# A four-layer graph network on one core: TensorE loops of one chunk, messages finished in two halves

**Profile.** One profiled execution on the slowest core, in us unless ns is written; L12 is line 12 of the kernel. 1 busy time (PEld: TensorE's weight loads), 2 busy tenths in 40 slices (PEclk: granted clock), 3 DMA queues, 4 the chain that ended last, 5 costly groups with the idle time before them and its releaser, 6 DMA issues. The chain is left out here.

```text
span 27161.2 us, 315919 instructions
## 1 busy us (share of the span) xinstructions
PE 16179.7 (60%) x98805; PEld 12079.2 (44%) x98808; DVE 16979.6 (63%) x40579; ACT 3692.9 (14%) x7407; POOL 19454.9 (72%) x17570
## 2 busy tenths in 40 slices
PE   4200000046666656888854888888888367777773
PEld 3200000035555534666633444444444256666662
DVE  9466666437777734666652666666666457676764
ACT  0000000022222221111101111111111011111110
POOL 0477777667777746777753777777777678888885
PEclk6555555555555556888865888888888678888886
DMA  3111111111111100111120111111111200000002
GB/s 123 46 32 33 32 33 32 26 18 32 31 31 32 31 16 20 24 25 24 25 71 10 20 19 19 19 20 19 19 19 19 68 19 20 21 20 21 20 21 69
DMA packets 1032557, 815.73 MB, mean 30 GB/s; under 512 B 602134, under 2 KB 922910, under 8 KB 1028512
## 3 DMA queue, kind: packets, MB, share of 16 engines
q0 software_dynamic: 561792, 189.30, 5.6%
q1 hardware_dynamic: 366264, 291.81, 4.1%
q10 hardware_dynamic: 104400, 333.49, 3.1%
HBM read 416.39 MB, written 396.80 MB: 30 GB/s over the span
## 5 line engine op out<-in xcount | busy, mean ns | idle before, releaser
L1352 POOL DMA_INDIRECT msgs<-msg_msg,msg_pos x4875 | 6814.5, 1398 | 1566.6 <-issue 1449.1
L873 POOL DMA_INDIRECT gat_got<-table,gat_idx x6250 | 5967.9, 955 | 1909.1 <-issue 1904.8
L1562 POOL DMA_INDIRECT sheaf_got<-table,sheaf_idx x3125 | 3245.9, 1039 | 953.3 <-issue 952.5
L1262 PE MATMUL sheaf_dps<-sheaf_dhotq,sheaf_dleft 128*128 128x392 bf16 x18000 | 3312.7, 342 | 0.7 <-DVE sheaf_dhotq L1247 0.7
L1262 PE MATMUL msg_dps<-msg_dhotq,msg_dleft 128*128 128x392 bf16 x16500 | 3282.7, 354 | 0.0
L1380 DVE TENSOR_TENSOR_SCAN msg_own<-keep_d,msg_own,msg_ex 128x25 f32<-128x25 f32 x6000 | 1091.0, 258 | 2412.1 <-DMA msg_ex<-ex 2412.1
L1403 PE MATMUL msg_fps<-ident,msg_outer 128*128 128x128 f32 x9375 | 1699.7, 332 | 1471.7 <-DVE msg_outer L1389 1471.7
L335 PE MATMUL hist_s_counts<-hist_s_hot_k,hist_s_hot_a 128*98 128x128 bf16 x3125 | 362.8, 313 | 3575.1 <-DVE hist_s_hot_k L288 3575.1
L1176 PE MATMUL place_look_ps<-place_nexts,place_hot_at 98*128 98x128 f32 x5000 | 1629.6, 466 | 1336.1 <-DVE place_same L1084 921.7
L1262 PEld LDWEIGHTS sheaf_dps<-sheaf_dhotq,sheaf_dleft 128*128 128x128 bf16 x18000 | 1818.5, 102 | 1262.0 <-issue 179.4
L1262 PEld LDWEIGHTS msg_dps<-msg_dhotq,msg_dleft 128*128 128x128 bf16 x16500 | 1740.6, 111 | 1136.3 <-issue 316.2
(11 more groups left out here) (465 smaller groups left out, 27670.1 us busy)
## 6 DMA issues: line engine op xcount, KB each, us to landing
gat_got<-table,gat_idx POOLq DMA_INDIRECT x6250
msg_ex<-ex SPq DMA_DIRECT2D x250, 400.0 KB
gat_sums<-gat_acc ACTq DMA_DIRECT2D x125, 675.0 KB, 3.3
msgs<-msg_msg,msg_pos POOLq DMA_INDIRECT x4875
tail_m<-msgs SPq DMA_DIRECT2D x75, 800.0 KB, 6.3
src_sums<-tail_acc ACTq DMA_DIRECT2D x75, 800.0 KB
gat_sums<-gat_acc ACTq DMA_DIRECT2D x125, 425.0 KB, 2.7
ex<-zeros ACTq DMA_DIRECT2D x25, 2000.0 KB
```

Source lines behind the costliest of these rows:

```text
L873: pool.indirect_dma_start(got[b][:, j, :], None, table, bass.IndirectOffsetOnAxis(idx[b][:, j:j + 1], 0)).then_inc(gathered[b], 16)
L1262: last = pe.matmul(self.acc[:, n, 0:self.BQ], left[:, s_, t, :], hot_q[:, t, n * self.BQ:(n + 1) * self.BQ], start=False, stop=False, skip ...
L1352: pool.indirect_dma_start(msgs, bass.IndirectOffsetOnAxis(pos[b][:, j:j + 1], 0), msg[b][:, j, :], None).then_inc(scattered[b], 16)
L1562: pool.indirect_dma_start(got[b][:, j, :], None, table3, bass.IndirectOffsetOnAxis(idx[b][:, j:j + 1], 0)).then_inc(gathered[b], 16)
```

**Old kernel.**

- median of 3 runs: 27099.24 us (27094.47 to 27100.72)
- the profiled execution: 27162.9 us, span 27161.2 us
- busy share of the span: PE 60%, PEld 44%, DVE 63%, ACT 14%, POOL 72%
- mean granted TensorE clock: 0.698 of full
- chain that ended last: the final layer norm on DVE, under 0.1% of the span

**Task.**

```python
x = layernorm(x + L0(x))   # two graph attention layers over E=400000 edges
x = layernorm(x + L1(x))   # m = silu(einsum('ei,ej,ijh->eh', x[dst], attr8, W)) @ lin; summed by src
x = layernorm(x + L2(x))   # sheaf layer: a small network per edge from x[src], x[dst]; summed both ways
x = layernorm(x + L3(x))   # sum over j of (attr16 @ kernel + bias).reshape(16,16)[i,j] * x[dst][j], by src
```

**Patch.**

- PE's loops of `gat2`, `msg1`, `sheaf` and `msg3` now hold one chunk (`run_single`). The buffer is chosen by a register: operands in `hot_a`, `hot_k`, `left` and `hot_q`, now one tile with the buffer as a dimension, are addressed with `bass.ds(r, 1)`. The columns of `DirectSums` go in an inner loop where there is more than one.
- The columns of a chunk are cut into two halves of 13 and 12 columns with four groups each (`halves`). PE has 8 groups instead of 7.
- In `messages`, `outer` is one tile per half instead of one per chunk parity; products, `finish`, `done` and the scatters go by halves, and DVE's order becomes scan(i+1), products of half 0 of i+1, `finish` of half 0 of i, products of half 1 of i+1, `finish` of half 1 of i, `sums.vector` of i. In `msg1` ACT does the exponential of half 0 behind the copy of group 5, and that of half 1 behind the copy of group 1 of the next chunk.
- `own` is stored column by column (`[P, CW, fills]`).
- In `sheaf` ACT copies `cat` by halves into `cat_h` (`hand`), and PE transposes from there.

```diff
+def run_single(eng, total, body):
+    body(0, 0, True)
+    body(1, 1, False)
+    with eng.Fori(1, total // 2) as h:
+        with eng.Fori(0, 2) as r:
+            body(2 * h + r, r, False)
+    if total % 2:
+        body(total - 1, 0, False)
+
+def halves(columns):
+    first = (columns + 1) // 2
+    cut = lambda lo, n: [list(range(lo + n * k // 4, lo + n * (k + 1) // 4)) for k in range(4)]
+    return cut(0, first) + cut(first, columns - first)
...
 # PlaceBySource.tensor
-            def tensor(self, pe, i, b, turn, first):
+            def tensor(self, pe, i, r, first):
+                def hot(tile, t):
+                    return tile[:, bass.ds(r, 1), t, :].rearrange("p b n -> p (b n)")
...
-                        last = pe.matmul(self.next_ps[0:NP, n * NK:(n + 1) * NK], hot_a[:, t, :], hot_k[:, t, :],
+                        last = pe.matmul(self.next_ps[0:NP, n * NK:(n + 1) * NK], hot(self.one_hots.hot_a, t),
+                                         hot(self.one_hots.hot_k, t),
...
 # DirectSums
-            def tensor(self, pe, i, b, t):
-                left, hot_q = self.left[b % self.depth], self.hot_q[b % self.depth]
+            def column(self, pe, i, r, t):
                 pe.wait_ge(self.hot, i * self.cd + t + 1)
+                at = bass.ds(t, 1)
                 for s_ in range(3):
+                    left = self.left[:, bass.ds(r, 1), s_, at, :].rearrange("p b t m -> p (b t m)")
                     for n in range(4):
-                        last = pe.matmul(self.acc[:, n, 0:self.BQ], left[:, s_, t, :],
-                                         hot_q[:, t, n * self.BQ:(n + 1) * self.BQ],
+                        hot_q = self.hot_q[:, bass.ds(r, 1), at, n * self.BQ:(n + 1) * self.BQ].rearrange(...)
+                        last = pe.matmul(self.acc[:, n, 0:self.BQ], left, hot_q, start=False, stop=False,
...
+            def tensor(self, pe, i, r, lo, hi):
+                if hi - lo == 1:
+                    self.column(pe, i, r, lo)
+                elif hi > lo:
+                    with pe.Fori(lo, hi) as t:
+                        self.column(pe, i, r, t)
...
 # messages: POOL
-                        pool.wait_ge(done, i + 1)
+                        pool.wait_ge(done, 2 * i + 1)
                         for j in range(cp):
+                            if j == parts[1][0]:
+                                pool.wait_ge(done, 2 * i + 2)
+                                pool.sem_inc(admitted, 1)
...
 # messages: DVE
-                            last = dve.tensor_tensor_scan(own[b][:, f, :], kp, ex[b][:, :, f], own[1 - b][:, f, CW - 1:CW],
+                            last = dve.tensor_tensor_scan(own[b][:, :, f], kp, ex[b][:, :, f], own[1 - b][:, CW - 1, f:f + 1],
...
+                    def multiply(i, b, turn, first, h):
+                        lo, hi = parts[h]
+                        if not (first and b == 0):
+                            dve.wait_ge(turned, U * i - U // 2 * (1 - h))
+                        mine = own[b][:, lo:hi, 0:D]
...
+                    def both(now, before):
+                        if now:
+                            spread_own(*now)
+                        for h in range(2):
+                            if now:
+                                multiply(*now, h)
+                            if before:
+                                post(*before, h)
+                        if before:
+                            sums.vector(dve, *before, msg[before[1]])
+                    run_turns_woven(dve, NCH, both)
...
 # messages: PE, in the loop over the groups
-                            if not first and g0 <= g < g0 + sums.cd:
-                                sums.tensor(pe, i - 2, b, g - g0)
+                            if not isinstance(i, int) or i > 1:
+                                if g % 2:
+                                    sums.tensor(pe, i - 2, r, g // 2 * sums.cd // 4, (g // 2 + 1) * sums.cd // 4)
...
 # messages: ACT, behind the copies of group g
-                        if exponential:
-                            act.wait_ge(asked, i + 1)
-                            act.activation(work[:, :, :], work[:, :, :], ACT.Exp).then_inc(said, 1)
+                            if exponential and g == 5:
+                                act.wait_ge(asked, 2 * i + 1)
+                                act.activation(work[0][:, :, :], work[0][:, :, :], ACT.Exp).then_inc(said, 1)
+                            if exponential and g == 1 and not (first and b == 0):
+                                act.wait_ge(asked, 2 * i)
+                                act.activation(work[1][:, :, :], work[1][:, :, :], ACT.Exp).then_inc(said, 1)
...
 # sheaf: ACT
+                    def hand(i, b, h):
+                        lo, hi = parts[h]
+                        act.copy(cat_h[h][:, :, :], cat[b][:, lo:hi, :, :].rearrange("p t s f -> p t (s f)")
+                                 ).then_inc(handed, 1)
...
 # finish3
-                return dve.tensor_tensor(msg[:, :, :], prod, own[:, D:2 * D, :].rearrange("p f t -> p t f"), ALU.add)
+                return dve.tensor_tensor(msg[:, :, :], prod, own[:, :, D:2 * D], ALU.add)
```

More of the change, by code:

```diff
@@ L958, in _ @@
                     extra.tensor_start(pe)
-                    run_turns(pe, NCH, lambda i, b, turn, first: extra.tensor(pe, i, b, turn, first))
+                    extra.tensor_run(pe)
         class CountSources:
@@ L1303, in messages @@
             attr_v, ex_v = edges(attr), edges(ex32)
-            groups = [list(range(t, min(t + 4, CW))) for t in range(0, CW, 4)]
+            groups = halves(CW)
             G = len(groups)
             U = G * lots
+            parts = [(0, groups[4][0]), (groups[4][0], CW)]
             with ExitStack() as ctx:
@@ L1649, in _, with turn_group @@
                 def _(pe):
-                    def turn_group(i, b, g, first):
-                        if not (first and b == 0 and g < 1):
+                    def turn_group(i, g, first):
+                        if g % 4 == 0:
+                            pe.wait_ge(handed, 2 * i + g // 4 + 1)
+                        if not (first and g < 1):
                             pe.wait_ge(copied, i * G + g)
@@ L1668, in body @@
                             if g + 1 < G:
-                                turn_group(i, b, g + 1, first)
-                            if not first:
-                                for t in range(g * sums.cd // G, (g + 1) * sums.cd // G):
-                                    sums.tensor(pe, i - 2, b, t)
+                                turn_group(i, g + 1, first)
+                            if not isinstance(i, int) or i > 1:
+                                sums.tensor(pe, i - 2, r, g * sums.cd // G, (g + 1) * sums.cd // G)
                             pe.wait_ge(rectified, i * G + g + 1)
-                            if g == 0 and not (first and b == 0):
+                            if g == 0 and not first:
                                 pe.wait_ge(taken, i)
@@ L1695, in body @@
                     def body(i, b, turn, first):
+                        act.wait_ge(paired, i + 1)
+                        act.wait_ge(spread_, i + 1)
+                        if not (first and b == 0):
+                            act.wait_ge(turned, G * i)
+                        hand(i, b, 0)
+                        hand(i, b, 1)
                         copy(i, b, 0, first)
```

176 lines of the change are left out of this document (89 added, 87 removed).

**Forecast.** POOL was taken to set the pace in `gat2`, `msg1`, `sheaf` and `msg3`. Only `msg3`'s products counted, 916 us less, other terms nothing: median 27099 - 916 = 26183, rounded to 26185; range 25930 to 26500.

**Outcome.** New time over old: 0.9611, so faster.

The changed kernel takes **26046.2 us** (median of 4 runs, 26044.8 to 26059.4), the kernel before 27100.0 on the same chip: ratio 0.9611, 95% interval 0.9595 to 0.9628. The forecast was 26185, its own range 25930 to 26500. The profiled execution took 26059.4 us, 2.1 above its span.

The account below looks back on a forecast made before the run.

Parts of the forecast that it names:

- Products at 1.09 ns per element by layout: `msg3`: contiguous `own` cuts products from 2.11 to 1.09 ns per element, halves 3.63 and 3.35 us; 916 us less.
- POOL loses length - 0.11 - phase: `msg3`: scatter meeting a product loses its length, less 0.11, less time to POOL's next start; 5.48 us for both halves.
- PE in `msg3` 30.05 us per chunk, hidden with little cover: `msg3`: PE works 30.05 us per chunk, 1.4 below POOL's 31.45, so it stays hidden.
- Register addresses and added branches at nothing: PE loops: register-addressed operands and about nine added branches per chunk cost nothing; upper end 0.56 us per `column`.
- `msg1` taken as nothing: `msg1`: change taken as zero, between 92 us less from shorter holds of POOL and 155 us more from a new wait.
- the new wait (+155): `msg1`: DVE waits for half 1's exponential, bringing DVE to 29.0 us per chunk; upper end, 155 us more.
- `sheaf` "still nothing": `sheaf`: register addresses (6.7 us per chunk uncovered) and ACT's copies (about a microsecond) fit PE's 8.4 us wait; no change.
- The other circle of `msg3`, 28.6 us: `msg3`: 28.6 us from end of scatters i-2 to start of scatters i, hidden behind POOL's 31.45 us.
- rival D: `msg3`: nothing holds POOL any more, the two-chunk circle of 27.05 us remains; 1462 us less, 25640; chance 0.02.
- A: PE in four stages: register addresses bind, 80 ns per matmul unhidden; 600 us more, 27700; chance 0.09.
- B: `msg3`: products stay at 2.11 ns per element, 38.0 us per chunk; 107 us less, 26990; chance 0.04.
- C: New waits bind: PE at 34 us per chunk in `msg3` (600 less), `msg1` at 29.0 (155 more); 26650; chance 0.14.

Follow-up runs that it names:

- The run with two inputs: Changed kernel plus, in `msg3`, two unused DVE products per chunk of 3072 numbers with both inputs from SBUF: 26658 us, ratio 0.9818.
- the version with all of it: Changed kernel with products by groups, `outered` raised by each group, `msg1`'s first exponential behind ACT's last copy, short sum before `dleft` in `sheaf`: 25600 us, 0.9437.

**Why the prediction was right, and where it was wrong.**

- **POOL bounds four stages, before and after:** right.
- **Products at 1.09 ns per element by layout:** right; 3627 and 3359 ns (forecast 3.63 and 3.35), and the run with the layout alone shows the cause.
- **POOL loses length - 0.11 - phase:** right; 5.52 us in the timeline above against 5.48. Over the 123 scatters that a product of `msg3` held in the kernel before, it is off by 0.013 us at most. The run with two inputs confirms the size, and in `sheaf` it gives 1.76 - 0.11 - 0.15 = 1.50 and 1.76 - 0.11 - 1.09 = 0.56, measured (less the undisturbed 0.95) 1.48 and 0.54. `dleft` took 0.64, not 0.47. Hence 31.61 instead of 31.45 us per chunk, 895 instead of 916. That the 0.11 fits a delay of 0.115 us after a release was misread: 0.11 = 0.97 - 0.86 is a part of the scatter that is not left over when the product ends, and shortens the loss, while a delay would lengthen it.
- **PE in `msg3` 30.05 us per chunk, hidden with little cover:** right; 29.5 to 29.7 where it binds.
- **Register addresses and added branches at nothing:** right, with and without cover. The line of `column` has 17219 register operations for 34500 matmuls, 46 ns each (median), where DVE's took 80:

```profile
L1288 PEldq FUSED_REGOPS  x17219: 42/46/168, 10430.9 to 25631.2; - x198
```

- **`msg1` taken as nothing:** wrong in size. The term was mis-sized by standing between its ends: the shorter holds (-92) and the new wait (+155) don't add, the longer of POOL's time and DVE's ring counts. The median came out 139 us below the forecast; 94 of them are this term. POOL's was 27.76 - 0.74 = 27.02 (measured 26.99), the ring's 29.0 was an upper end, and in the run it is no longer than POOL's. The lower end was the answer: -94.
- **`sheaf` "still nothing":** wrong by up to 69 us. The step asked only whether PE or ACT would become late, not whether DVE's instructions would meet POOL's at another phase, though the formula for the loss has the phase in it.
- **The other circle of `msg3`, 28.6 us:** wrong, without effect on the sum. I took the held scatter for the last of its chunk. At the stage's start, where the first 20 scatters are chunk 0, the rows settle it:

```profile
21741.54 3.98 POOL L1389 DMA_INDIRECT msgs<-msg_msg,msg_pos  x1 [0.30 <-issue]
...
21746.89 0.33 SPq L1372 DMA_DIRECT2D msg_pos<-pos_rows  x1
```

This is the 20th; SP goes on 1.37 us after its end, not 13.31. In the chunk of the earlier trace rows the scatter that ends 1.37 us before SP's 23828.67 is the ninth behind the held one:

```profile
23826.33 0.97 POOL L1352 DMA_INDIRECT msgs<-msg_msg,msg_pos  x1 [0.31 <-issue]
```

POOL's stream passed the wait for `done` at 23815.42, with these nine still to run, so the "<-DVE msg_msg" beside the scatter at 23815.66 names the wait of a later one. The circle is some 12 us shorter than I had it, and rival D's 25640 was too low: with nothing held PE binds at 29.5 us.
- **Rivals:** A fell by the two runs with fixed addresses, B by the two on the layout. Of C, the wait is there but binds only once POOL is faster, as the run with the products by groups shows.

**What to carry to other kernels.**

Where POOL sets the pace with indirect DMAs, count DVE's instructions with two SBUF inputs: each costs POOL about its length, less the time to POOL's next start. Make them shorter (contiguous inner operands), cut them below POOL's step, or shift them past a start. With one operand in PSUM, as in the `gat` stages here, nothing was held. Of two ends of an unknown cost, ask whether they add or whether the longer one counts, before taking the middle.

**What the runs showed of the hardware.**

- Two sums of 3.34 us with one SBUF input cost POOL nothing, two products of 3.35 us with two inputs 4.4 us per chunk. The Trainium skill, page "SBUF — State Buffer", section "Who interferes with whom", says so of both: sums never contend, two inputs contend with what GpSimd reads. Its inference that descriptor generation is not stalled holds here for plain DMAs (537 ns beside a product) and not for indirect scatters (up to 4.27 us in the changed kernel). My prediction set the page aside as a whole; the rule on reads stands.
- Cutting one held instruction into four lets POOL in at the boundaries: 6.1 us held per chunk of `msg3` became 2.0, though DVE's products grew from 7.0 to 7 x 0.956 + 1.217 = 7.9 us. POOL also waits there (209 of 2500 us), but in `msg1` of the version with all of it, where it doesn't, 19 x (1.117 - 0.97) = 2.8 us became 1.1.
- DVE instructions of 2.42 and 3.48 us with one operand from SBUF and one from PSUM held no gather of POOL (the longest of 6250 took 1098 ns).
- A delay of 353 ns on an engine that is not the bottleneck made a kernel 0.24% faster (0.15 to 0.33%).
